# The keys' projection split while the pipeline fills, and fetched from DRAM straight into the stacked rows

**Profiler page.** How to read it: one execution, slowest core, us unless ns; L and a number is a source line. 1 busy time by engine, 2 the same in 40 slices (tenths; PEclk the granted TensorE clock), 3 DMA queues, 4 the chain that set the end, 5 groups by cost and what they waited for, 6 DMA issues and landing times.

```text
span 732.9 us, 10864 instructions
## 1 busy us (share of the span) xinstructions
PE 700.3 (96%) x3708; PEld 557.1 (76%) x3708; DVE 495.8 (68%) x770; ACT 375.1 (51%) x728; POOL 234.1 (32%) x194
## 2 busy tenths in 40 slices
PE   5999999999999999999999999999999999999996
PEld 5898777777877777787777778777777877777786
DVE  5475776858678685867868587685858768584723
ACT  5666354555535456553545655355564535556231
POOL 2761323434133343413334341333424133340300
PEclk9999999999999999999999999999999999999998
DMA  9632030400303030030303003030300303020101
GB/s 319 245 112 94 21 132 8 141 12 26 120 20 131 7 133 18 15 130 20 131 7 121 30 13 131 20 131 7 112 34 19 131 20 131 8 85 1 43 30 58
DMA packets 28927, 54.39 MB, mean 74 GB/s; under 512 B 7258, under 2 KB 16106, under 8 KB 26730
## 3 DMA queue, kind: packets, MB, share of 16 engines
q1 hardware_dynamic: 28473, 53.34, 21.6%
q10 hardware_dynamic: 432, 0.77, 0.3%
HBM read 34.56 MB, written 19.54 MB: 74 GB/s over the span
## 4 chain that ended last, share of the span: by engine, by line
PE 81%; DVE 9%; issue 5%; ACT 3%; DMA 1%; DVEq 0%; ACTq 0%
PE late L828 15%; PE late L830 14%; PE late L829 14%; PE late L1019 8%; PE early L914 4%; PE early L933 4%; DVE outT L735 3%; DVE q_stack L643 3%; DVE k_parts L628 2%; PE early L828 2%; PE early L830 2%; PE early L829 2%; PE evens L945 2%; PE odds L945 2%; PE late L866 2%
## 5 line engine op out<-in xcount | busy, mean ns | idle before, releaser
L388 POOL TENSOR_TENSOR xT_lo<-xT,xT_hi 128x512 fp32r<-128x512 f32 x60 | 75.6, 1290 | 222.8 <-DVE xT_hi L658 222.8
L420 POOL TENSOR_TENSOR x1T_lo<-x1T,x1T_hi 128x512 fp32r<-128x512 f32 x64 | 89.0, 1420 | 160.0 <-ACT x1T_hi L555 160.0
L828 PE MATMUL late<-x1T_hi,w1T_hi 128*128 128x512 f32 x256 | 103.9, 406 | 16.0 <-DVE outT L735 16.0
L510 ACT ACTIVATE hT<-late,b 128x512 f32<-128x512 f32 x64 | 44.0, 688 | 121.7 <-PE late L830 121.4
L829 PE MATMUL late<-x1T_lo,w1T_hi 128*128 128x512 f32 x256 | 100.9, 394 | 0.0
L830 PE MATMUL late<-x1T_hi,w1T_lo 128*128 128x512 f32 x256 | 100.9, 394 | 0.0
L828 PE MATMUL late<-hT_hi,w2T_hi 128*128 128x512 f32 (+1 forms) x248 | 98.7, 398 | 0.0
L830 PE MATMUL late<-hT_hi,w2T_lo 128*128 128x512 f32 (+1 forms) x248 | 97.3, 392 | 0.0
L829 PE MATMUL late<-hT_lo,w2T_hi 128*128 128x512 f32 (+1 forms) x248 | 96.8, 390 | 0.0
L669 DVE TENSOR_TENSOR hT_lo<-hT,hT_hi 128x512 fp32r<-128x512 f32 x64 | 44.0, 687 | 74.2 <-ACT hT_hi L511 74.2
L675 DVE SCALAR_TENSOR_TENSOR x2T<-late,b,x1T 128x512 f32<-128x512 f32 (+1 forms) x62 | 44.7, 720 | 57.6 <-PE late L830 57.6
(11 more groups left out here) (186 smaller groups left out, 1353.2 us busy)
## 6 DMA issues: line engine op xcount, KB each, us to landing
outT_dram<-outT SPq DMA_DIRECT2D x64, 256.0 KB, 2.2
xT<-xT_dram SPq DMA_DIRECT2D x15, 1024.0 KB, 5.6
late_keysT<-ctxT_dram SPq DMA_DIRECT2D x17, 240.0 KB, 2.5
keys<-ctx_dram SPq DMA_DIRECT2D x16, 240.0 KB, 3.3
v_ones<-v_kept SPq DMA_DIRECT2D x15, 120.0 KB, 2.1
x1T<-ctxT_dram SPq DMA_DIRECT2D x6, 240.0 KB, 6.0
xT<-xT_dram SPq DMA_DIRECT2D x4, 256.0 KB, 7.3
x2T<-w1T_dram SPq DMA_DIRECT2D x1, 1024.0 KB, 8.6
```

The costliest lines, as they stand in the source:

```text
L388: nc.gpsimd.tensor_tensor(xT_lo[:, c, :], xT[p][:, c, :], xT_hi[:, c, :].bitcast(fp32), SUB).then_inc(x_split, 1)
L420: nc.gpsimd.tensor_tensor(x1T_lo[:, c, :], x1T[:, c, :], x1T_hi[:, c, :].bitcast(fp32), SUB).then_inc(x1_split, 1)
L510: nc.scalar.activation(hT[:, c % 2, :], late[c % 2][:, :], ACT.Relu, bias=b1[:, c:c + 1])
L828: nc.tensor.matmul(out, w_hi, m_hi, start=first and n == 0, stop=False)
```

**Starting point.**

| | before |
|---|---|
| device time, median of 3 | 734.78 us |
| profiled execution's own time | 734.66 us |
| its span | 732.9 us |
| PE (TensorE matmul) busy | 700.3 us, 96% |
| DVE (VectorE) busy | 495.8 us, 68% |
| ACT (ScalarE) busy | 375.1 us, 51% |
| POOL (GpSimd) busy | 234.1 us, 32% |
| granted TensorE clock, mean | 0.994 of full |
| chain that ended last | PE 81%, DVE 9%, issue 5%, ACT 3%, DMA 1% |

**Reference program.**

```python
# B=16, 512 queries, 120 keys, D=512, 8 heads of 16; float32
Qh = (x @ W_q).reshape(b, lq, H, DK)
Kh = (ctx @ W_k).reshape(b, lk, H, DK)
Vh = (ctx @ W_v).reshape(b, lk, H, DV)
attn = softmax(einsum('bqhd,bkhd->bhqk', Qh, Kh) / sqrt(DK))
X = x + einsum('bhqk,bkhd->bqhd', attn, Vh).reshape(b, lq, H * DV) @ W_o
x2 = relu(X @ w1.T + b1) @ w2.T + b2 + X
w = softmax(einsum('brd,bfd->brf', x2, ctx))
out = x2 + einsum('brf,bfd->brd', w, ctx)
```

**Modification.** K is split into its hi and lo parts once per group in the filling part (ScalarE rounds, VectorE subtracts), and both parts are kept in DRAM. For each batch six transfers write the hi part twice and the lo part once, for even and odd heads, straight into `k_stack`; they wait until the scores of the batch before have been computed. The work of `round_k`, `split_k` and `build_k` in each step is gone, and only batch 0 is built in the old way. The masked rows of `k_stack` that belong to the other head of a pair keep the zeros that were written at the start. The parts now lie in `hT_hi` and `hT_lo` until they are stored, and some waits on these stores move from VectorE's first step to ScalarE's and VectorE's next one. `neg_max` shrinks from 104 columns to 8, so its transposes give 8 rows instead of 104. The diff, with little context:

```diff
@@ -95,7 +94,7 @@
         q_stack = sb("q_stack", [PART, PAIRS, QUERIES], fp32r)
-        neg_max = sb("neg_max", [PART, TILES, STACK_MAX])
+        neg_max = sb("neg_max", [PART, TILES, HEADS])
         probs = sb("probs", [KEYS, HEADS, QUERIES])
@@ -121,7 +120,7 @@
-        k_kept = nc.dram_tensor("k_kept", (BATCHES, PROJ, KEYS), fp32, kind="Internal").ap()
+        k_kept = nc.dram_tensor("k_kept", (2, BATCHES, PROJ, KEYS), fp32, kind="Internal").ap()
         v_kept = nc.dram_tensor("v_kept", (BATCHES, KEYS, HEADS * PAIR_ROWS), fp32, kind="Internal").ap()
@@ -131,8 +130,7 @@
                      [hT[:, 0, 0:CHUNKS * KEYS], hT[:, 1, 0:CHUNKS * KEYS], late_keysT[:, :, :].rearrange("p c k -> p (c k)")]]
-        k_home = [attnT[:, 0:CHUNKS * KEYS], x1T[:, 0, 0:CHUNKS * KEYS], x1T[:, 1, 0:CHUNKS * KEYS],
-                  late_probs[:, :, :].rearrange("p t k -> p (t k)")]
+        k_hi_home, k_lo_home = [hT_hi[:, g, :] for g in range(4)], [hT_lo[:, g, :] for g in range(4)]
         v_home = [[keys[0][:, :], keys[1][:, :]], [x2T[0:KEYS, 0, :], x2T[0:KEYS, 1, :]],
@@ -262,10 +260,11 @@
             def keep_k(g):
-                sp.wait_ge(group_k_copied, g + 1)
+                sp.wait_ge(group_k_split, g + 1)
                 size = len(GROUPS[g])
-                sp.dma_start(k_kept[GROUPS[g].start:GROUPS[g].stop].rearrange("b r k -> r b k"),
-                             k_home[g][:, 0:size * KEYS].rearrange("r (b k) -> r b k", k=KEYS)).then_inc(group_k_kept[g], 16)
+                for part, home in enumerate((k_hi_home[g], k_lo_home[g])):
+                    sp.dma_start(k_kept[part, GROUPS[g].start:GROUPS[g].stop].rearrange("b r k -> r b k"),
+                                 home[:, 0:size * KEYS].bitcast(fp32).rearrange("r (b k) -> r b k", k=KEYS)).then_inc(group_k_kept[g], 16)
             def keep_v(g):
@@ -276,8 +275,14 @@
             def load_k(n):
-                sp.wait_ge(k_built, 2 * n)
-                sp.dma_start(k_raw[0:PAIR_ROWS, :, :], k_kept[bass.ds(n, 1)].rearrange("o (pair r) k -> r (o pair) k", r=PAIR_ROWS)).then_inc(k_loaded, 16)
+                sp.wait_ge(score_mm, HEADS * n)
+                stack = k_stack[:, :, :].bitcast(fp32).rearrange("r (pair odd) k -> r odd pair k", odd=2)
+                for rows, part in enumerate((0, 0, 1)):
+                    for odd in range(2):
+                        first_row = rows * PAIR_ROWS + odd * HEAD_DIM
+                        sp.dma_start(stack[first_row:first_row + HEAD_DIM, odd, :, :],
+                                     k_kept[part, bass.ds(n, 1)].rearrange("o (pair odd d) k -> odd d (o pair) k", odd=2, d=HEAD_DIM)[odd]
+                                     ).then_inc(k_loaded, 16)
             def load_v(n):
@@ -309,9 +314,9 @@
             keep_v(0)
-            sp.wait_ge(group_k_kept[0], 16)
+            keep_k(1)
+            sp.wait_ge(group_k_kept[0], 32)
             load_k(1)
-            keep_k(1)
             keep_v(1)
@@ -324,7 +329,7 @@
             for g in range(1, len(GROUPS)):
-                sp.wait_ge(group_k_kept[g], 16)
+                sp.wait_ge(group_k_kept[g], 32)
                 sp.wait_ge(group_v_kept[g], 32)
             def step(pair, p, loads=True, last=False):
@@ -370,16 +375,16 @@
-            def build_k(n):
-
-                pool.wait_ge(k_split, n + 1)
+            def build_first_k():
+
+                pool.wait_ge(k_split, 1)
                 stack = k_stack[0:STACK, :, :].rearrange("r (pair odd) k -> r pair odd k", odd=2)
                     nc.gpsimd.tensor_tensor(stack[:, :, odd, :], k_parts[:, :, :].bitcast(fp32), rows, MULT).then_inc(k_built, 1)
-                    pool.wait_ge(k_built, 2 * n + odd + 1)
-
-            build_k(0)
+                    pool.wait_ge(k_built, odd + 1)
+
+            build_first_k()
             def split_x(n, p):
@@ -412,15 +417,11 @@
                     pool.wait_ge(keys_split, b + 1)
-                if not has_late:
-                    build_k(a + 1)
                 if has_early:
                     pool.wait_ge(x1_split, CHUNKS * (a + 1))
-                if has_early and has_next and has_late:
-                    build_k(a + 1)
@@ -432,10 +433,6 @@
-            def round_k(n):
-                act.wait_ge(k_loaded, 16 * n)
-                nc.scalar.copy(k_parts[0:PAIR_ROWS, :, :], k_raw[0:PAIR_ROWS, :, :]).then_inc(k_rounded, 1)
-
             def copy_first_v():
@@ -443,14 +440,10 @@
-            def copy_group_k(g):
+            def round_group_k(g):
                 act.wait_ge(group_k_mm, g + 1)
-                if g == 1:
-                    act.wait_ge(group_v_mm, 1)
-                if g == 3:
-                    act.wait_ge(group_v_mm, 3)
                 width = len(GROUPS[g]) * KEYS
-                nc.scalar.copy(k_home[g][:, 0:width], late[0][:, 0:width]).then_inc(group_k_copied, 1)
+                nc.scalar.copy(k_hi_home[g][:, 0:width], late[0][:, 0:width]).then_inc(group_k_rounded, 1)
             def copy_group_v(g):
@@ -490,7 +483,7 @@
             copy_first_v()
-            copy_group_k(0)
+            round_group_k(0)
             act.wait_ge(w1_loaded, 16)
@@ -503,6 +496,8 @@
                 def relu(c):
                     act.wait_ge(up_mm, CHUNKS * b + c + 1)
+                    if first:
+                        act.wait_ge(group_k_kept[c], 32)
                     if first and c == 0:
@@ -515,7 +510,7 @@
                         nc.scalar.copy(q_stack[STACK:STACK_MAX, 2 * half:2 * half + 2, :],
-                                       evens[STACK:STACK_MAX, :].unsqueeze(1).to_broadcast([HEADS, 2, QUERIES])).then_inc(max_stacked, 1)
+                                       evens[0:HEADS, :].unsqueeze(1).to_broadcast([HEADS, 2, QUERIES])).then_inc(max_stacked, 1)
                 def exp(i):
@@ -565,7 +560,7 @@
                     if not has_late:
-                        copy_group_k(1)
+                        round_group_k(1)
                     for i in range(4, HEADS):
@@ -573,17 +568,16 @@
                         round_w2(c)
-                    copy_group_k(2)
+                    round_group_k(2)
                 if has_late:
                 if not has_late:
-                    round_k(a + 1)
                     stack_q(a + 1)
                     copy_group_v(2)
-                    copy_group_k(3)
+                    round_group_k(3)
                 if not has_early:
@@ -600,15 +594,12 @@
                 if has_next and has_late:
-                    round_k(a + 1)
                     stack_q(a + 1)
         def _(dve):
-            nc.vector.memset(neg_max[:, :, :], 0.0).then_inc(neg_max_cleared, 1)
-            dve.wait_ge(neg_max_cleared, 1)
             dve.wait_ge(wq_split, 1)
@@ -621,12 +612,10 @@
-            def split_k(n):
-
-                dve.wait_ge(k_rounded, n + 1)
-                nc.vector.tensor_tensor(k_parts[2 * PAIR_ROWS:STACK, :, :], k_raw[0:PAIR_ROWS, :, :], k_parts[0:PAIR_ROWS, :, :].bitcast(fp32), SUB)
-                nc.vector.tensor_copy(k_parts[PAIR_ROWS:2 * PAIR_ROWS, :, :].bitcast(fp32),
-                                      k_parts[0:PAIR_ROWS, :, :].bitcast(fp32)).then_inc(k_split, 1)
+            def split_group_k(g):
+                dve.wait_ge(group_k_rounded, g + 1)
+                width = len(GROUPS[g]) * KEYS
+                nc.vector.tensor_tensor(k_lo_home[g][:, 0:width], late[0][:, 0:width], k_hi_home[g][:, 0:width].bitcast(fp32), SUB).then_inc(group_k_split, 1)
             def split_first_k():
@@ -661,7 +650,7 @@
                     scores = early[i % 4][:, 0:HALF * KEYS].rearrange("q (h k) -> q h k", k=KEYS)
-                    at = STACK + HALF * half
+                    at = HALF * half
                     nc.vector.reduce_max(neg_max[:, t, at:at + HALF], scores, AX.X, negate=True).then_inc(max_done, 1)
                 def split_h(c):
@@ -672,6 +661,8 @@
                     dve.wait_ge(down_mm, CHUNKS * b + c + 1 + CHUNKS * (half or 0))
+                    if first and c in (0, 2):
+                        dve.wait_ge(group_v_kept[1 + c // 2], 32)
                     nc.vector.scalar_tensor_tensor(x2T[:, c, queries], bank[:, 0:width], b2[:, c:c + 1], x1T[:, c, queries], ADD, ADD).then_inc(x2_done, 1)
                 def late_maxima(half=None):
@@ -701,8 +692,6 @@
                     dve.wait_ge(even_numer_done, a + 1)
-                    if not has_late:
-                        dve.wait_ge(group_k_kept[0], 16)
                     nc.vector.scalar_tensor_tensor(attnT[:, :], odds[:, :], pair_rows[:, 1:2], even_numer[:, :], MULT, ADD).then_inc(numer_done, 1)
                 def invert(half):
@@ -730,6 +719,8 @@
                 def out(c):
                     dve.wait_ge(out_mm, CHUNKS * b + c + 1)
+                    if c == 0 and first:
+                        dve.wait_ge(group_v_kept[3], 32)
                     if c == 0 and not first:
@@ -745,8 +736,6 @@
                 def x1(c):
                     dve.wait_ge(wo_mm, CHUNKS * a + c + 1)
```

(27 more changed lines are left out.)

**Predicted.** TensorE was taken to bound the kernel. Between an upper sum of 14 x 1.55 = 22 us and a lower of 16.0, it expected 20 us less, thus 715 us, range 710 to 721.

**Outcome.** Run time went down by 3.5%.

The changed kernel takes 708.47 us (median of 4, 707.29 to 709.46), the kernel before 734.82 us (median of 4). The ratio is 0.9647, with a 95% interval of 0.962 to 0.9674: 26.35 us less.

What follows compares the result with a forecast made beforehand.

Steps and rivals of the forecast that it cites:

- The wait at up(0): End of each step: TensorE idles 1.15 us while VectorE's K copy delays out; goes whole, 1.3 us a step by starts.
- The wait at rank: Rank matmuls start about 0.25 us behind TensorE's beat because the second Q split ends late; this loss goes too.
- The size: Whole kernel: upper sum 14 x 1.55 = 22 us, lower 16.0; 20 us less expected, thus 715 us.
- the listed wait: TensorE's wait for the out operations at step ends in the profile: 14 times, 16.0 us in all, taken as lower sum.
- The transfers: Six a batch, issued mid-step, over 10 us before rank; if late, 28 us more, about 743 us; slower 0.04.
- The filling part: Four group subtractions added; the last stands ahead of x1 at 48.88 us and may delay it about 0.6 us, once.
- Narrower maxima and GpSimd's relief: Narrower transposes bring little, as the same 128 columns move; GpSimd's two multiplications leave every step, no separate gain given.

**Why the prediction was right in direction and too small.**

**The wait at up(0), the first matmuls of a step: right.** The prediction said that VectorE's subtraction and copy of K held back out, and out the first matmul of the next step, 1.15 us in each of 14 steps. This is the main cause of the gain, 1.32 us a step by the starts. With ScalarE's rounding and VectorE's two operations put back into the changed kernel, results unused, it took 733.51 us, where the changed kernel takes 708.47 and the kernel before 732.72 beside it; TensorE waited for out 16.0 us in all again, as before, and not at all in the changed kernel. ScalarE's rounding belongs to that path: VectorE waited 0.83 us for it in each step ahead of its own 2.57 us, and the rounding was not tried by itself.

**The wait at rank, the first scores of a step: right.** The second loss, rank starting 0.25 us off TensorE's beat because the Q split ended late, measured 0.24 us in the step read. It exists by itself: with only the rounding and the subtraction put back, up(0) started on time and rank was still 0.24 us late, and the kernel took 713.99 us.

**The size: this is the step that failed.** The prediction put the gain of a step at no more than 1.55 us (1.3 at up(0), 0.25 at rank), 22 us in all, then took 20 us between that and the 16.0 us of the listed wait, and drew the range from 710 to 721 us; 708.47 us was measured, 26.35 us less. Two errors lie in it. First, each pause costs more than its own length: the matmul behind it is slow as well. The second matmul of up(0) followed the first after 0.330 us and not 0.239, the second of rank after 0.216 and not 0.115. That is 0.19 us a step, 2.7 us in all, and 1.75 us a step, 24.5 us, is what the starts of the two traces show at these places. Second, the listed wait of 16.0 us was taken as a lower bound and averaged in, although the prediction's own argument by starts (the matmul could follow after 0.23 us) had already given the larger number. The profile's wait runs from a matmul's modelled end to the next start; with overlapping matmuls it understates the loss, here 1.15 us against 1.316. The whole step gained 1.79 us, 25.0 us in 14. What the medians add beyond that goes with the granted clock of single executions: at equal mean clock (0.993 to 0.994) the kernels stood at 709.46 and 734.66 us, 25.2 us apart, and executions of either kernel at 0.993 to 0.994 took about 2 us longer than those at 0.996 and above. Why some executions keep the higher clock is open.

**The transfers: right.** Six transfers a batch, feared as the way to a slower end, landed 1.8 us after their issue, over 20 us before rank needed them.

**The filling part: smaller than said.** The prediction let the last group subtraction delay the additions behind it on VectorE (x1) by 0.6 us. They moved from 48.88 to 49.05 us, and TensorE lost 0.25 us once.

**Narrower maxima and GpSimd's relief: right to count them as nothing.** With GpSimd's two masked products a step put back, the kernel took 708.24 us against 708.47. The narrow maxima were not undone by themselves, but their transposes stand 0.109 us apart in both traces, and the kernel with them and with K's rounding, subtraction and copy was as slow as the kernel before (1.0009, 0.9997 to 1.0021). That the same number of columns moves is a reason that fits and that no run tests.

**What order alone could give.** In the kernel before, K's split moved behind the outs brought 2.3 us (730.43 against 732.72 us): TensorE's 16.0 us wait for out became one of 19.2 us for the stacked K, which now came late out of VectorE and GpSimd.

**What to carry to other kernels.**

Where a busy engine waits on a side engine, look at what stands ahead of the releasing operation in that engine's queue; if that work depends on data known long before, do it once in the filling part and let a transfer, which has a step's time to land, deliver the result in its final place. Size such a wait by the starts of the instructions on both sides, against the beat of undisturbed ones, and take in the first few behind the pause; don't average that figure with the profile's waits. Before moving the work merely further down the queue, follow its own consumers to the same engine: the wait may come back under another name.

**What the runs showed of the hardware.**

The second matmul behind a pause on TensorE came late as well: by 0.09 us at up(0) and 0.10 us at rank. No run shows why. The same surcharge at rank appeared in every run in which rank had been held (second start after 0.216, 0.217, 0.217 and 0.213 us in the step read), and in neither of the two in which it had not (0.115 and 0.114 us).

The same two VectorE operations cost 1.17 and 1.40 us ahead of out but 0.65 and 0.40 us behind it. Ahead of it GpSimd's x1T_lo subtractions were running: four of them took 5.64 us beside the K work (5.24 us in the changed kernel). In the filling part of the kernel before, with GpSimd idle, the two took 0.65 and 0.40 us too. VectorE's operations that read PSUM and one SBUF tile (out, the Q split) kept their time beside GpSimd. The Trainium skill, page "SBUF — State Buffer", section "Who interferes with whom", says that a VectorE instruction with two SBUF inputs contends with a GpSimd one that reads SBUF, that a copy in a two-port mode contends with GpSimd too, and that a VectorE instruction with a single SBUF input outside those modes doesn't. The traces here agree with it, by the numbers above; in which mode the copy ran they do not show. So by this comparison the 2.57 us that stood ahead of out were 1.05 us of work and 1.5 us that came with GpSimd's work beside it; no run took x1T_lo away, so that split rests on the comparison of the two places.
